# Two addends of 58 attention numerators go straight to TensorE, with products one pair earlier and a ring of seven

**Trace summary.** How to read it: one execution, slowest core, us unless ns; L and a number is a source line. 1 busy time by engine, 2 the same in 40 slices (tenths; PEclk the granted TensorE clock), 3 DMA queues, 4 the chain that set the end, 5 groups by cost and what they waited for, 6 DMA issues and landing times.

```text
span 1945.4 us, 29603 instructions
## 1 busy us (share of the span) xinstructions
PE 1751.6 (90%) x10668; PEld 850.0 (44%) x10671; DVE 1756.3 (90%) x1762; ACT 1720.0 (88%) x1853; POOL 1688.9 (87%) x720
## 2 busy tenths in 40 slices
PE   7899889999999889999898999889899888999786
PEld 6454335454555344544443344334344333443242
DVE  4898898989998988989999999999899998899987
ACT  2889999999999888999999999899889998899927
POOL 3788898889888888889889999899889998899975
PEclk9899999999999999999999999899999999999998
DMA  6332221322322333411432121222122113111156
GB/s 156 84 91 60 74 57 46 100 65 61 98 81 83 97 105 89 126 38 54 117 84 59 49 71 46 66 65 59 46 56 73 51 35 95 34 44 37 60 197 195
DMA packets 135326, 150.89 MB, mean 78 GB/s; under 512 B 32876, under 2 KB 76908, under 8 KB 134892
## 3 DMA queue, kind: packets, MB, share of 16 engines
q1 hardware_dynamic: 134604, 148.21, 27.0%
q10 hardware_dynamic: 576, 0.79, 0.2%
HBM read 57.44 MB, written 36.45 MB: 48 GB/s over the span
## 4 chain that ended last, share of the span: by engine, by line
PE 37%; ACT 24%; DVE 19%; issue 12%; SPq 3%; POOL 3%; DMA 2%; DVEq 0%; POOLq 0%; ACTq 0%
ACT yb L996 9%; PE sc L1204 8%; DVE gb L1367 8%; ACT yb L998 8%; DVE gb L1439 7%; ACT gb L961 6%; PE ov L1178 5%; PE dn L1178 5%; PE it L1092 4%; PE it L1068 3%; PE it L1096 3%; SPq L594 3%; PE it L1129 3%; PE it L1075 1%; PE sc L1207 1%
## 5 line engine op out<-in xcount | busy, mean ns | idle before, releaser
L920 POOL TENSOR_TENSOR yb<-yb 128x1024 f32<-128x1024 f32 x544 | 1498.3, 2766 | 213.8 <-DVE gb L1439 199.3
L1367 DVE TENSOR_TENSOR gb<-gb,yb 128x1024 f32<-128x1024 f32 x544 | 773.9, 1423 | 0.7 <-POOL yb L920 0.6
L1439 DVE TENSOR_TENSOR gb<-sc,yb 128x1024 f32<-128x1024 f32 x544 | 661.7, 1216 | 112.6 <-ACT yb L998 110.2
L996 ACT ACTIVATE yb<-sc 128x1024 f32<-128x1024 f32 x544 | 552.0, 1015 | 144.7 <-PE sc L1204 50.6
L998 ACT ACTIVATE yb<-yb 128x1024 f32<-128x1024 f32 x544 | 575.7, 1058 | 17.2
L961 ACT ACTIVATE gb<-gb 128x1024 f32<-128x1024 f32 x544 | 566.4, 1042 | 0.0
L1204 PE MATMUL sc<-qmv,kst 128*128 128x512 f32 (+3 forms) x1280 | 456.0, 438 | 115.3 <-DVE gb L1439 112.5
L1204 PEld LDWEIGHTS sc<-qmv,kst 128*128 128x128 f32 x1280 | 219.9, 196 | 545.1 <-DVE gb L1439 342.2
L1178 PE MATMUL ov<-gb,vv 128*32 128x512 f32 (+3 forms) x2560 | 300.6, 551 | 15.6 <-DVE oT L1387 10.5
L1178 PE MATMUL dn<-gb,ones 128*32 128x512 f32 (+3 forms) x2560 | 301.0, 552 | 0.0
L1092 PE MATMUL it<-hT,wT 128*128 128x512 f32 x488 | 239.8, 611 | 1.6 <-ACT area L973 1.6
(11 more groups left out here) (147 smaller groups left out, 1139.0 us busy)
## 6 DMA issues: line engine op xcount, KB each, us to landing
qmv<-stage SPq DMA_DIRECT2D x378, 64.0 KB
kst<-stage SPq DMA_DIRECT2D x372, 64.0 KB
area<-in_x_dram SPq DMA_DIRECT2D x50, 256.0 KB, 2.9
wf_d<-area SPq DMA_DIRECT2D x21, 256.0 KB, 2.0
wT<-wf_d SPq DMA_DIRECT2D x21, 256.0 KB, 3.0
h_d<-area SPq DMA_DIRECT2D x16, 256.0 KB, 3.3
hT<-h_d SPq DMA_DIRECT2D x4, 1024.0 KB, 6.4
o_d<-oT SPq DMA_DIRECT2D x4, 1024.0 KB, 6.3
```

Of the source, the lines that this page charges most:

```text
L920: pool.tensor_tensor(y, y, y, ALU.mult).then_inc(s_y2, 1)
L996: act.activation(yview(n), sc[:, n % SLOTS], ACT.Square).then_inc(s_s2, 1)
L1367: dve.tensor_tensor(gview(n), gview(n), yview(n), ALU.add).then_inc(s_num, 1)
L1439: dve.tensor_tensor(gview(n), sc[:, n % SLOTS], yview(n), ALU.mult).then_inc(s_g, 1)
```

**Starting point.**

| what | value |
|---|---|
| measured, median of 3 | 1958.31 us |
| the profiled execution's own time, its span | 1947.16 us, 1945.4 us |
| PE busy | 1751.6 us (90%) |
| DVE busy | 1756.3 us (90%) |
| ACT busy | 1720.0 us (88%) |
| POOL busy | 1688.9 us (87%) |
| granted TensorE clock, mean | 0.972 of full speed |

**Task.**

```python
# x: (2, 2048, 512) f32, 16 heads of 32; per batch W[id] and the language's W1, b1, W2, b2, gamma, beta
h = x @ cond_W[id] + cond_b[id]
q, k, v = split_heads(h @ w_qkv.T)
s = q @ k.T / sqrt(32) - abs(i - j) * slope[head]          # later keys are masked out
num = 0.5 * (1 + s * rsqrt(1 + s * s))                      # rational softmax
o = (num / (num.sum(-1) + 1e-6)) @ v
x = x + o @ w_out.T
a = x + relu(x @ W1 + b1) @ W2 + b2                         # language adapter
z = layernorm(a) * gamma + beta
out = x + int8_linear(z)                                    # one scale from max|z| over everything
```

**Patch.** For the pairs in `TWICE` (58 of 544, at least eight apart, picked by a plan of VectorE's load) VectorE forms no sum. GpSimd writes y^2 of such a pair into an eighth tile, `square`, and TensorE multiplies both `(1 + g)^2` and `square` with the same weights and accumulates. Value products stand four pairs behind the scores and sums over ones five, and `gb` has seven ring slots besides `square`. The constants REGROUP, INVERT, ROWS and NORM grow by one, so that the steps after the denominator keep their places. At the end of the kernel the order in which residual tiles are loaded into `gb` follows the new ring.

```diff
-GRING = 8
+GRING = 7
 NUM_LAG = 2
-LAG = 5
-REGROUP = 2
-INVERT = 3
-ROWS = 4
-NORM = 7
+LAG = 4
+REGROUP = 3
+INVERT = 4
+ROWS = 5
+NORM = 8
+APART = 8
+BEFORE = 3
...
+def by_load(groups):
+    weight = {"q": 1.4, "k": 1.4, "w2": 1.8, "fb": 0.4, "rt": 0.0, "a": 0.0, "zt": 0.0}
+    n_pairs = len(groups[0].pairs)
+    load = [0.0] * (len(groups) * n_pairs + LAG + 2)
+    for i, g in enumerate(groups):
+        for e in g.events:
+            if e[0] == "qk":
+                k = i * n_pairs + e[1]
+            elif e[0] == "item":
+                load[k] += weight.get(e[1].name[0], 0.65)
+                load[k + 1] += 0.7 * (e[1].name[0] == "zt")
+            elif e[0] == "step":
+                load[k] += 0.7 * (e[1].name[0] == "c8")
+        for last in g.last:
+            load[i * n_pairs + last + LAG + 1] += 1.3
+    n_last = len(groups) * n_pairs - 12
+    best = [0.0] * (n_last + APART)
+    for n in reversed(range(n_last)):
+        best[n] = max(best[n + 1], load[n + BEFORE] + 0.3 + best[n + APART])
...
+        square = gb[:, GRING, :].rearrange("p (h n) -> p h n", h=2)
+        def summed(n):
+            return n + 1 - sum(m <= n for m in TWICE)
...
-                    pool.tensor_tensor(y, y, y, ALU.mult).then_inc(s_y2, 1)
+                    if n in TWICE and n != TWICE[0]:
+                        pool.wait_ge(s_pv, products_until(TWICE[TWICE.index(n) - 1]))
+                    pool.tensor_tensor(square if n in TWICE else y, y, y, ALU.mult).then_inc(s_y2, 1)
...
-                    if n >= YRING:
-                        act.wait_ge(s_num, n - YRING + 1)
+                    if n >= YRING and n - YRING in TWICE:
+                        act.wait_ge(s_y2, n - YRING + 1)
+                    elif n >= YRING:
+                        act.wait_ge(s_num, summed(n - YRING))
...
+            def addends(n):
+                return (gview(n), square) if n in TWICE else (gview(n),)
...
                 if is_v:
-                    pe.wait_ge(s_num, n0 + len(plain.units[i]))
+                    for n in range(n0, n0 + len(plain.units[i])):
+                        if n in TWICE:
+                            pe.wait_ge(s_y2, n + 1)
+                            pe.wait_ge(s_g2, n + 1)
+                        else:
+                            pe.wait_ge(s_num, summed(n))
                 for n, p in pieces:
-                    lhsT = vv[:, p.kb, p.head * D:(p.head + 1) * D] if is_v else ones[:, :]
-                    r = pe.matmul((ov if is_v else dn)[p.head * D:(p.head + 1) * D, p.q0:p.q0 + p.width], lhsT,
-                                  gview(n)[:, p.bank, p.at:p.at + p.width], start=(p.kb == 0), stop=(i in plain.last_unit))
+                    for a, tile in enumerate(addends(n)):
+                        lhsT = vv[:, p.kb, p.head * D:(p.head + 1) * D] if is_v else ones[:, :]
+                        r = pe.matmul((ov if is_v else dn)[p.head * D:(p.head + 1) * D, p.q0:p.q0 + p.width], lhsT,
+                                      tile[:, p.bank, p.at:p.at + p.width], start=(p.kb == 0 and a == 0), stop=(i in plain.last_unit and a == (n in TWICE)))
...
             def numerator(n):
+                if n in TWICE:
+                    return
                 dve.wait_ge(s_y2, n + 1)
                 dve.wait_ge(s_g2, n + 1)
                 dve.tensor_tensor(gview(n), gview(n), yview(n), ALU.add).then_inc(s_num, 1)
```

More of the change, by code:

```diff
@@ L226, in item @@
         return [job.name for job in self.items].index(name)
+def by_load(groups):
[17 more added lines that the diff above has]
+        best[n] = max(best[n + 1], load[n + BEFORE] + 0.3 + best[n + APART])
+    chosen, n = [], 0
+    while n < n_last:
+        if best[n] > best[n + 1]:
+            chosen.append(n)
+            n += APART
+        else:
+            n += 1
+    return chosen
 def adaln_attn_ffn(nc, x, ids_cond, ids_lang, cond_w, cond_b, w_qkv, w_out, slopes, W1, b1, W2, b2,
@@ L278, in adaln_attn_ffn @@
     TOTAL = B * NG * PAIRS
+    TWICE = by_load((opening, spare_a, spare_b, closing, joining, late_a, late_b, ending))
     class Setup:
@@ L356, in adaln_attn_ffn @@
         yb = sb("yb", [P, YRING, 2 * CH])
-        gb = sb("gb", [P, GRING, 2 * CH])
+        gb = sb("gb", [P, GRING + 1, 2 * CH])
         den = sb("den", [P, CH])
@@ L532, in adaln_attn_ffn @@
         SUMS = [span for span in SUMS if span[0] < span[1]]
-        N_FIRST = (USED[1] < KB) + (USED[0] > 0)
+        N_FIRST = 1 + (USED[0] > 0)
         AHEAD = 2 * (KB - DONE) - (DONE - 2 * TT)
@@ L841, in _ @@
                 load_sums(i)
-            sp.wait_ge(s_num, TOTAL)
+            sp.wait_ge(s_num, summed(TOTAL - 1))
             for j in range(DONE, KB):
```

**Effect.** Slower: a run takes 0.91% more time than it did.

The kernel after takes 1977.32 us, median of 4 runs (1973.0 to 1982.09), against 1958.65 us before: a ratio of 1.0091, 95% interval 1.0073 to 1.011. It is slower by some 19 us, where 6 us less were forecast. The profiled execution of before took 1947.16 us, which is 11.5 us under its kernel's median; that of after took 1973.0 us, 4.3 us under.

What follows compares the result with a forecast made beforehand. No single engine was taken to bound the pair loop, with TensorE, VectorE and ScalarE each over 90% busy. 25 + 2 - 21 = 6 us less of 1958.3 gave 1952 us, range 1930 to 1980.

Steps and rivals of the forecast that it cites:

- the price of the products: On TensorE, both products run twice for 58 pairs: 1.106 us per pair, 64 us, of which 21 us at the end.
- strongest way to the other side: On TensorE, the second addend serializes on its strip: 1.7 us a pair, 99 us in all, ending at about 1978 us.
- slower: Whole kernel slower than before by over 0.3%, chance 0.34.
- The share at the end: Products were 10% of the chain, 195 us of 602, so a third of TensorE's added work sets the end.
- The relief: On VectorE, 58 sums of 1.423 us removed, 82.5 us; a fifth gives 16.6 us, estimated 25 us for chosen places.
- ScalarE's slot: ScalarE's wait for a y slot (19.7 us) shortens as 58 slots come free at the square: about 2 us.
- the lag was taken as free: Value products one pair earlier: scores and item work mostly fill the gap before VectorE's sum; no cost in the total.

**Why the prediction was wrong.**

**The main cause.** TensorE has to multiply a second addend for 58 of the 544 pairs, and that costs it 1.68 us a pair, 97 us in all. The sum taken from VectorE was 1.42 us a pair, and more of TensorE's work reached the end: the chain of work that ended last held TensorE for 37% and VectorE for 19% before the change. Measured apart, on the change's own lags and ring of seven without any chosen pair (1968.5 us): doubling the products alone took 2012.0 us, 43.5 us more; leaving out the 58 sums alone took 1939.9 us, 28.6 us less. Both together took 1977.3 us. Without the second addend's products, and with all else of the change kept, the kernel is faster than before by 0.9%; with them it is slower by 0.9%. The price decides the sign.

**The step that failed first: the price of the products.** It was taken as the average of a pair, 601.6 us over 544 pairs or 1.106 us, 64 us for 58 pairs, with a third of it at the end: 21 us. Measured were 97 us of work in the change and, with the doubled products alone, 105 us of work and 43.5 us at the end. The average holds because four heads work side by side on four strips of 32 columns. The second addend has the same output rows as the first, so it queues behind it on two strips while the other two have nothing left to do: 1.86 us instead of 1.00 us for each product of such a unit. The trace shows it instruction by instruction: four start together, four more 0.45 us later, then two and two. Doubling both pairs of the unit, four strips, took 1.87 to 1.88 us, and 113 doubled pairs held TensorE no longer than 58.

The page TensorE: Matmul & The Clock Gate of the Trainium skill, section Part 3: Packing small matmuls, says that the array can be addressed in tiles of 32x32 and that several matmuls then run in it at once. The traces agree, with eight instructions on four strips in 1.00 us.

The prediction named this queue as its strongest way to the other side, at 1.7 us a pair, 99 us and 1978 us, and gave "slower" 0.34. The price a pair was right there. That 1978 us lies within 1 us of the measured time is in part luck, as it had no term for the lag and the ring (8.6 us). The rows for that reading were there: two heads of four cannot use four strips.

**The share at the end** was a smaller part of the miss: 43.5 of 105 us, two fifths, against a third. TensorE's share of the chain went from 37% to 59%, and it was busy 196.75 of 200 us between 300 and 500 us, against 187.37 before. The share taken from the old chain came out too low for an engine at 94% that was given more work.

**The relief was about right in size.** 25 us for the sums and 2 us for ScalarE's slot were forecast; 28.6 us were measured. The work removed was larger than forecast, though: VectorE's busy time fell by 96.0 us instead of 82.5, since the sums that stayed got shorter too (1440 to 1392 ns). Of the 96.0 us 30% reached the end, more than the fifth that was read from the old chain. That this comes from choosing the places is not shown, as no run places them evenly.

**The second step that failed: the lag was taken as free.** The argument was that scores and item work fill the time until VectorE has the sum. The shorter lag alone took 1964.96 us against 1958.81, 0.34% more (0.19 to 0.49%); lags and ring of seven together took 0.64% more (0.41 to 0.88%). TensorE's matmuls did wait longer ahead of the value products, with the shorter lag alone 10.8 instead of 4.9 us for the sum and 26.0 instead of 9.2 us for the bank that VectorE empties, a wait that the prediction did not look at. But the scores waited 28 us less for VectorE, and in all TensorE stood idle 192.1 us against 193.8 before. So on the waits the argument held in sum. The cost shows as TensorE's busy time, 20.6 us longer for the same work, beside a mean granted clock (1.00 would be 2.4 GHz throughout) of 0.962 instead of 0.972. (The traced execution of before was a fast one; by the medians the clocks are 0.961 and 0.967, and the times 6 us apart.) The prediction had no term for the clock. What lowered the clock is open.

**How far the clock carries the sizes.** Here is an estimate from the times and granted clocks of all runs. Within each kernel a higher clock goes with a shorter time; one common slope is 1.3 us per 0.001 (0.8 to 2.0 by kernel). Read at one clock of 0.967, the kernel before stands at 1958 us, that with the shorter lag alone at 1957, and that with lags and ring at 1960. Doubled products then cost 52 us, whether one pair or both of a unit are doubled, and the relief is 23 us. The difference, 29 us, is about what the change shows above lags and ring at that clock (30 us). By the plain medians the parts give 8.6 + 43.5 - 28.6 = 23.5 us, against 18.7 us measured, with median clocks of 0.9765 for the change and 0.967 for before. So the change got back some 13 us by its higher clock. The estimate supposes that the slope found inside a kernel also holds between kernels; no run sets the clock by itself. The sign of the result and its main cause do not hang on it.

**What to carry to other kernels.**

Before work goes to TensorE on a narrow strip, price it from the depth of the queue on its strip and not from the average of packed matmuls: in this kernel one added pass for two heads cost as much as one for four. When work is moved between two engines that are both near 90% busy, compare the price on the receiver with the relief on the giver, each by itself: one kernel has the price alone and one the relief alone. When a kernel gets slower and a wait has grown, look at the engine's idle time in all and at its granted clock before the wait is called the cause: here the grown wait was made up for elsewhere.

**What the runs showed of the hardware that was not expected.**

The kernel with the shorter lag alone has the same TensorE instructions as before, and yet its TensorE is busy 1772.2 us against 1751.6. Its mean granted clock is 0.962, that of before 0.972 (1.00 would be the level of 2.4 GHz throughout). As an estimate, 0.010 of the span of 1964 us is 20 us, the size of the difference in busy time. These are single profiled executions, but runs of the two kernels at the same clock take about the same time: at 0.962 to 0.963 before took 1962.3 to 1968.3 us in four runs, the shorter lag 1961.8 to 1966.1 us in four.

More work on TensorE did not always come with a higher clock. The change shows 0.974 to 0.978 in its four runs. With the same number of products doubled but all sums kept the clock was 0.965 to 0.968, and with both pairs of the units doubled 0.971 to 0.976. What sets these apart is open.

An f32 matmul of 128 rows, 32 columns of weights and 512 columns of data shows as two instructions, and four heads of them take 0.99 to 1.00 us together. In the kernel's text both addends of one head stand back to back, and still the first instructions of all four strips start within 0.04 us of each other. The count of instructions, 12 or 16, did not show in the time of a doubled unit: 1.86 against 1.87 to 1.88 us. Another order of the addends was not run.
